# Attention and a ternary feed-forward on one core: v's eighth staging tile, first statistics and u's transposes moved

## The edit

The eighth tile of v in the first stage (V = 7) is staged in `stg[:, 1, 0]` rather than in `vsg[:, 1]`; the first later user of that buffer (Q = 17) waits for its store. In the first pair the statistics of the next rows, their gathering and the logarithm come one part later. In the last pair u's transposes and the copy to `ut` move from the sixth and seventh part to the second (`d == 1`), and the wait for the copy moves from the last tile's first transposition to the sixth tile's second one. After the last pair, the post-processing of that pair and two other pieces change places with the rows and the low-rank factor in the programs of PE, ACT and VectorE.

```diff
@@ -260,6 +260,10 @@
 
             return stp[:, (Q + 6) % STG] if Q < 16 else stg[:, Q % 2]
 
+        def stage_v(V):
+
+            return stg[:, 1, 0, :].bitcast(F32) if V == 7 else vsg[:, V % 2, :]
+
         def stored(e, Q):
 
             if Q < 16:
@@ -350,7 +354,7 @@
                 for r in range(RING):
                     e.wait_ge((s_vb if t else s_va)[r], 16 * ((last - 1 + (last - 1 + r) % 2) // 2 + 1))
             e.dma_start(vsc[b % 2, :, :, t, :].rearrange("q p d -> p q d"),
-                        vsg[:, V % 2, :].rearrange("p (q d) -> p q d", q=NP)).then_inc(s_vsg[V % 2], 16)
+                        stage_v(V).rearrange("p (q d) -> p q d", q=NP)).then_inc(s_vsg[V % 2], 16)
 
         def sync_store(e, T):
 
@@ -798,7 +802,7 @@
                 e.wait_ge(s_rln, 2 * (NPAIR - NP + i) + 2)
             elif u4:
                 e.wait_ge(s_tt, u4 - 1 if m == 3 else u4)
-            if i == 7 and m == 0:
+            if i == 6 and m == 1:
                 e.wait_ge(s_w2v, 2)
             else:
                 tile_read(e, 24 * B - 1)
@@ -808,7 +812,7 @@
 
         def pe_low_rank_u(e):
 
-            e.wait_ge(s_tt, 28)
+            e.wait_ge(s_tt, 25)
             e.wait_ge(s_w2v, 1)
             for g in range(2):
                 t = e.transpose(ps[:, 6, g * 128:(g + 1) * 128], us[:, 8 * g:8 * g + 8, :].rearrange("p t r -> p (t r)"),
@@ -919,7 +923,7 @@
                         pe_ternary(e, P - (NPAIR - NP) - 1, TERNARY.index(d))
                     if P == NPAIR - 1 and d >= 6:
                         pe_ternary(e, NP - 1, d - 6)
-                    if P == NPAIR - 1 and d == 5:
+                    if P == NPAIR - 1 and d == 1:
                         pe_low_rank_u(e)
                     if d == 5 and P + 1 < NPAIR:
                         pe_shift(e, flag, P + 1)
@@ -942,8 +946,8 @@
             pe_turn_rows(e, 0, 2)
             pe_low_rank_weights(e, 3)
             pe_turn_rows(e, 0, 3)
+            pe_low_rank(e, 0)
             pe_post(e, NPAIR - 1, 3)
-            pe_low_rank(e, 0)
 
             for n in range(NB2):
                 for i in range(16):
@@ -1012,12 +1016,15 @@
                 elif Q >= 18:
                     stored(e, Q - 2)
                     e.wait_ge(s_qx, Q - 1)
+                elif Q == 17:
+
+                    e.wait_ge(s_vsg[1], 16 * 4)
                 e.activation(stage(Q)[:, 0, :], ps[:, bk, :], ACT.Copy).then_inc(s_qh, 1)
             else:
                 V = 4 * C + i - 8
-                if V >= 2:
+                if V >= 2 and V != 7:
                     e.wait_ge(s_vsg[V % 2], 16 * (V // 2))
-                e.activation(vsg[:, V % 2, :], ps[:, bk, :], ACT.Copy, scale=TINY).then_inc(s_v, 1)
+                e.activation(stage_v(V), ps[:, bk, :], ACT.Copy, scale=TINY).then_inc(s_v, 1)
 
         def act_exp(e, P, k, c):
             gg = 16 * P + k
@@ -1150,7 +1157,7 @@
                     if d == 5:
                         act_sum_ln(e, P, 0)
                         act_sum_exp(e, P, 0)
-                    if d == 2 and P % 4 == 0 and part_of(P):
+                    if d == (2 if P else 3) and P % 4 == 0 and part_of(P):
                         act_part_ln(e, w)
                     act_posts(e, P, d, 0)
                     act_exp(e, P, k, 1)
@@ -1182,9 +1189,9 @@
             act_turn_rows(e, 0, 2)
             act_low_rank_weights(e, 3)
             act_turn_rows(e, 0, 3)
+            act_low_rank(e, 0)
             act_post(e, NPAIR - 1, 4, 0)
             act_post(e, NPAIR - 1, 4, 1)
-            act_low_rank(e, 0)
             act_post(e, NPAIR - 1, 6, 1)
             for n in range(NB2):
                 for i in range(16):
@@ -1553,10 +1560,10 @@
                             dve_low(e, 24 + 3 * P + d // 2, TILE_BANK[d // 2])
                         if (d, half) in ((2, 1), (4, 0), (6, 0)) and more:
                             dve_bound(e, 24 + 3 * P + d // 2 - 1)
-                        if (d, half) == (0, 1) and P < 4 * (NC - 3) - 3:
+                        if (d, half) == (0 if P else 1, 1) and P < 4 * (NC - 3) - 3:
                             dve_part_stats(e, P)
                         if P % 4 == 0 and part_of(P):
-                            if (d, half) == (1, 0):
+                            if (d, half) == (1 if P else 2, 0):
                                 dve_part_gather(e, w)
                             if (d, half) == (4, 0):
                                 dve_part_newton(e, w)
@@ -1576,7 +1583,7 @@
                             dve_turn_ternary(e, tile - 1, TERNARY.index(d))
                         if tile == NP - 1 and d >= 6 and half == 1:
                             dve_turn_ternary(e, tile, d - 6)
-                        if P == NPAIR - 1 and (d, half) == (6, 0):
+                        if P == NPAIR - 1 and (d, half) == (1, 1):
 
                             e.wait_ge(s_w2p, 1)
                             e.wait_ge(s_sc, n_half(16 * (NPAIR - 2) + 15, 1))
@@ -1601,12 +1608,12 @@
             dve_low_rank_weights(e, 1)
             dve_turn_rows(e, 0, 1)
             dve_turn_ternary(e, 7, 2)
+            dve_turn_rows(e, 0, 2)
+            dve_low_rank_weights(e, 2)
+            dve_turn_rows(e, 0, 3)
             dve_post(e, NPAIR - 1, 1, 0)
-            dve_low_rank_weights(e, 2)
-            dve_turn_rows(e, 0, 2)
+            dve_low_rank_weights(e, 3)
             dve_turn_ternary(e, 7, 3)
-            dve_turn_rows(e, 0, 3)
-            dve_low_rank_weights(e, 3)
             dve_low_rank(e, 0)
             dve_post(e, NPAIR - 1, 5, 1)
             dve_post(e, NPAIR - 1, 7, 1)
```

## The program it belongs to

```python
# x: (8, 1024, 512), 16 heads of 32; LN is a layer norm without weights
q, k, v = split(LN(x) @ w_qkv)
a = softmax(q1 k1^T / sqrt(32)) - lam * softmax(q2 k2^T / sqrt(32))   # q, k halved per head
out = a @ v                                    # (8, 16, 1024, 32)
out_n = out / rms(out) * norm_w * 0.2
x = x + out_n.reshape(b, H * s, HD).transpose(0, 2, 1).reshape(b, s, e) @ wo
# feed-forward: w is replaced by its ternary form times a row scale
y = LN(x)
h = bitlinear(y, w_fc) + gate * (y @ v.T @ fast_b.T @ u.T)    # u: 2048 x 16, v: 16 x 512 (not attention's v)
x = x + bitlinear(relu(h) ** 2, w_proj)
```

## Baseline

| | before |
|---|---|
| median of three runs | 3849.42 us |
| the profiled execution's own time | 3850.31 us |
| its span in the trace | 3848.6 us |
| mean granted TensorE clock | 0.996 of full speed |
| PE busy | 3768.8 us (98%) |
| VectorE (DVE) busy | 3179.5 us (83%) |
| ScalarE (ACT) busy | 2824.3 us (73%) |
| chain that ended last | PE 82%, ACT 10%, issue 3%, DVE 3%, DMA 1% |

### Its profile

One profiled execution on the slowest core, in us unless ns is written; L12 is line 12 of the kernel. 1 busy time (PEld: TensorE's weight loads), 2 busy tenths in 40 slices (PEclk: granted clock), 3 DMA queues, 4 the chain that ended last, 5 costly groups with the idle time before them and its releaser, 6 DMA issues.

```text
span 3848.6 us, 57684 instructions
## 1 busy us (share of the span) xinstructions
PE 3768.8 (98%) x21960; PEld 2071.8 (54%) x21960; DVE 3179.5 (83%) x3072; ACT 2824.3 (73%) x3681; POOL 25.3 (1%) x28
## 2 busy tenths in 40 slices
PE   8899999999999999999999999999899999999999
PEld 6344444444444444444444444333388888888887
DVE  5899999999999999999999999999855555555554
ACT  3889889899998988988988988989733333333333
POOL 0000000000000000000000000000100000000000
PEclk9999999999999999999999999999999999999999
DMA  6534444444444443443444334444100101011010
GB/s 193 113 91 95 97 100 92 96 100 94 99 97 92 99 99 93 97 104 91 92 100 97 89 88 103 95 94 87 36 31 22 44 22 44 23 34 33 23 44 22
DMA packets 213108, 304.70 MB, mean 79 GB/s; under 512 B 90352, under 2 KB 110832, under 8 KB 212272
## 3 DMA queue, kind: packets, MB, share of 16 engines
q1 hardware_dynamic: 212656, 300.31, 32.6%
q10 hardware_dynamic: 128, 0.03, 0.0%
HBM read 180.72 MB, written 117.44 MB: 77 GB/s over the span
## 4 chain that ended last, share of the span: by engine, by line
PE 82%; ACT 10%; issue 3%; DVE 3%; DMA 1%; SPq 0%; ACTq 0%; DVEq 0%
PE ps L650 19%; PE ps L625 14%; PE ps L751 12%; PE ps L732 12%; PE ps L561 9%; ACT pr L1037 6%; PE ps L708 5%; PE ps L564 3%; PE ps L674 3%; DVE acc L1384 2%; PE ps L737 2%; ACT xin L990 1%; ACT rl L1043 1%; ACT rl L1047 1%; PE ps L785 1%
## 5 line engine op out<-in xcount | busy, mean ns | idle before, releaser
L1037 ACT ACTIVATE pr<-ps 128x1024 f32<-128x1024 f32 x2048 | 1982.5, 1030 | 238.7 <-PE ps L625 233.1
L1384 DVE TENSOR_TENSOR acc<-acc,pr 128x2048 f32<-128x2048 f32 x752 | 1719.5, 2287 | 49.0 <-ACT pr L1037 19.6
L650 PE MATMUL ps<-pr,vst 128*32 128x512 f32 x8192 | 1016.9, 600 | 0.0
L625 PE MATMUL ps<-qst,kst 50*128 50x512 f32 x4096 | 806.5, 461 | 46.6 <-ACT pr L1037 41.7
L625 PEld LDWEIGHTS ps<-qst,kst 50*128 50x128 f32 x4096 | 342.4, 184 | 726.4 <-ACT pr L1037 540.1
L1195 ACT ACTIVATE rb<-ps,scf 128x512 f32<-128x512 f32 x256 | 176.2, 688 | 388.7 <-PE ps L737 388.7
L650 PEld LDWEIGHTS ps<-pr,vst 128*32 128x32 f32 x8192 | 208.9, 109 | 432.8 <-issue 422.5
L751 PE MATMUL ps<-tP,hh_ 128*128 128x512 f32 x1024 | 404.5, 395 | 1.7 <-DVE hl_ L1621 1.7
L732 PE MATMUL ps<-yh,tT 128*128 128x512 f32 x1024 | 405.3, 396 | 0.0
L732 PE MATMUL ps<-yl,tT 128*128 128x512 f32 x1024 | 399.9, 391 | 0.0
L1619 DVE TENSOR_TENSOR sb<-rb 128x512 f32<-128x512 f32 x256 | 176.9, 691 | 269.5 <-ACT rb L1195 267.8
(11 more groups left out here) (169 smaller groups left out, 3455.2 us busy)
## 6 DMA issues: line engine op xcount, KB each, us to landing
qst<-q_scratch SPq DMA_DIRECT2D x128, 256.0 KB, 4.7
kst<-k_scratch SPq DMA_DIRECT2D x128, 256.0 KB, 7.2
q_scratch<-stg SPq DMA_DIRECT2D x112, 256.0 KB
k_scratch<-stg SPq DMA_DIRECT2D x112, 256.0 KB
v_scratch<-vsg SPq DMA_DIRECT2D x64, 256.0 KB, 3.0
qst<-q_scratch SPq DMA_DIRECT2D x128, 128.0 KB, 5.1
kst<-k_scratch SPq DMA_DIRECT2D x128, 128.0 KB, 7.8
vst<-v_scratch SPq DMA_DIRECT2D x128, 128.0 KB, 4.7
```

Of the source, the lines that this page charges most:

```text
L625: ins = e.matmul(ps[:, 2 * c + hh, :], kst[rows, r, j, t * 128:(t + 1) * 128], qst[rows, r, j, c * 512:(c + 1) * 512], start=True, stop=True)
L650: ins = e.matmul(ps[32 * c4:32 * c4 + 32, 4 + j, :], vst[:, r, t, 32 * hh:32 * hh + 32], pr[:, sl, c, hh, :], start=(t == 0), stop=(t == 7 ...
L1037: e.activation(pr[:, sl, c, :, :], ps[:, 2 * c:2 * c + 2, :], ACT.Exp, scale=SCALE).then_inc(s_exp, 1)
L1384: e.tensor_tensor(acc[:, j, :], old, new, ALU.add).then_inc(s_add, 1)
```

## Timing with the edit

The edit hardly moved the run time (-0.15%).

The changed kernel takes 3843.86 us (median of 20 runs, 3840.95 to 3845.87) against 3849.44 us before (20 runs): 5.6 us less, ratio 0.9985 with a 95% interval of 0.9978 to 0.9991. The profiled execution spans 3842.3 us (3848.6 before).

What follows compares the result with a forecast made beforehand. Savings ahead of long PE-bound stretches were taken to reach the end whole: 3 + 0.5 + 2.5 + 2 + 0.5 = 8.5 us, so 3849.4 - 8.5 = 3840.9 us, range 3836.5 to 3845.5.

Steps and rivals of the forecast that it cites:

- the earlier first score: First pair: v's eighth tile copied without waiting for a store, first score near 98.5 us, held by shift rows; about 3 us saved.
- matmuls spared the low clock: First pair: a shorter PE pause may spare some of the slow matmuls behind it; counted as 0.5 us.
- what is saved there reaches the end whole: All three changed places lie ahead of long PE-bound stretches, so savings at each should reach the end whole.
- the later statistics only let VectorE's first add go ahead: First pair: moving the statistics later only lets VectorE's first add go ahead; no separate size given.
- The last pair: No PE wait for the copy of u's transposes: PE gains about 2.7 us, VectorE's adds limit it to 2.5 us.
- 2 us for the order: After the last pair: the low-rank product no longer waits 1.98 us behind VectorE's two ot operations and a cast.
- 0.5 us for the clock: After the last pair: perhaps 0.5 us more from the clock, beyond the removed wait.
- The feared stall: Last pair: late u copy stalls PE at the sixth tile's second transposition, time near 3852 us; slower given 0.04.

## Review

### Why the prediction was right in its range and wrong at the start

**What made the kernel faster.** Of the 5.6 us nearly all comes from two places near the end of attention. In the last pair PE used to wait 2.69 us for the copy of u's transposes before it turned the last weight tile, and its clock fell behind that wait; with the transposes alone moved to the pair's second part the stretch from the last row sums to the feed-forward's first down product shrank by 3.1 us (44.94 to 41.87). Behind the last pair the low-rank product used to wait for work that could come later; with the new order alone the same stretch shrank by 2.9 us through the order. Together they make 38.89 us of 44.94 in the changed kernel's trace: 6.05 us, as against 6.0 from the two parts alone.

The times agree, but are too coarse to size the parts: with the transposes alone the kernel took 3846.36 us and with the new order alone 3844.34 us, where the kernel before took 3848.20 us beside them (ratios 0.9993, 0.9983 to 1.0002, and 0.9990, 0.9980 to 0.9999). The sizes also hang on how long the clock stays low behind the old wait: with the change at the start alone, which leaves the end as it was, the same stretch took 44.29 us, and against that trace the changed kernel gains 5.4 us.

**Step by step.**

- The prediction gave the first pair 3 us for the earlier first score and 0.5 us for matmuls spared the low clock. The first score did come 2.5 us sooner, held up by the landing of the shift rows, as forecast. The half microsecond came in this trace, since the clock behind the pause was low for some 3 to 4 us instead of some 7: the last exponentials ahead of the first row sum were 2.95 us ahead. In four other traces with the same early start it was low for some 7 us, and they were 2.3 to 2.5 us ahead. But the second pair was only 0.14 us ahead: this is the step that failed, the sentence that what is saved there reaches the end whole.
- It said that the later statistics only let VectorE's first add go ahead. That add did come sooner, by 1.7 us against the same kernel with the statistics back in their old part, but on balance the move cost time, for which the prediction had no term. In the old part the 2.47 us cost little: before, they fell in time in which VectorE had no add to do, and with the early start they put off its first add only; one part later they stand between adds, and at the first row sum PE waits 1.03 us for the last add. From the exponentials just ahead to the row sum's logarithm the lead falls from 2.95 to 1.71 us with the statistics late (2.28 to 1.19 in a second trace), and only from 2.42 to 2.39 us with them back, and from 2.47 to 2.45 us with two adds halved instead.
- The rest of the lead goes at the fall of the granted clock to 0.5 (1.2 GHz) near 140 us, in the second pair. In the changed kernel PE had been busy 9.06 of the 11 us ahead of it, with pauses of at most 0.89 us; sixteen products then took 3.09 instead of 1.92 us, and 1.6 us of lead were gone. The prediction had no term for it. It also happened in one of three traces with the old start and stayed away in one of five with the new one, at a like busy time (9.05 of 11 us), so what decides it stays open, as does whether the new start makes it likelier. The Trainium skill, "TensorE: Matmul & The Clock Gate", Part 1 on the clock gate, says of the slow matmuls at a kernel's start that their number is "run-variable". A later fall varies in these traces too: with the same program up to there the clock fell in two and stayed in one.
- The last pair was put at 2.5 us, out of a PE wait of 2.69 us and VectorE's idle time of about 3 us; it gave 3.02 us against the trace of before and 1.7 us against the trace with the change at the start alone, in which the clock behind the same wait was low for a shorter time; the prediction had no term for the clock there. VectorE did bound the gain, as forecast: PE's last products with v in the pair started 6.0 us sooner (2756.16 instead of 2762.16 us), VectorE's adds ended only 3.2 us sooner. The stretch after it was put at 2 us for the order and 0.5 us for the clock; it gave 1.99 us up to the low-rank product and 0.94 us behind it, since that product no longer runs into the low clock (its eight matmuls took 1.96 us instead of 2.74 until the next instruction of PE).
- The feared stall at the second transposition of the last tile but one (`i == 6`, called the sixth in the forecast) did not come: the copy of u ran at 2727.79 us, and the transposition at 2728.60, at the place it had before (2728.81).

So 8.5 us were forecast and 5.6 measured: by these traces the end gave 5.95 us where 5.0 were forecast, and the 3.5 us of the start were nearly all missing. The time lies in the range, and within 0.2% of before, where the forecast leaned to more than 0.2%. That the two errors offset each other in part is luck: the prediction gave no reason for the surplus at the end, which shrinks to 0.4 us against the trace with the change at the start alone.

The start in itself gained nothing that can be measured: with it alone the kernel took 3848.42 us, ratio 0.9997 (0.9988 to 1.0007). Its worth in a trace is 1.2 to 1.7 us at the first row sum, less 1.6 us where the clock falls. The times cannot settle terms of this size, since the first stage alone differs by up to 3.3 us between traces; events counted from a common instruction do.

### What to carry to other kernels

A wait that is taken away is worth what the next engine in line leaves of it: before work is put later, look whether it stood in an engine's idle time, where it cost nothing, and what it will stand in front of. Operations that nothing waits for belong behind the last one that a pause of the main engine ends on: moving two VectorE operations and a cast behind the rows was worth about as much here as taking away a wait of 2.7 us. Lead gained early in a chain that two engines share need not arrive; follow it event by event, counted from an instruction ahead of the change. And measure the old code in more than one trace: the same unchanged end took 44.94 us in one and 44.29 us in another.

### What the hardware showed

- The granted clock of PE fell to 0.5 for some 3 to 4 us near 140 us in five of eight traces, and cost 1.6 us each time (1.57 to 1.64). In the changed kernel PE was busy 9.06 of the 11 us ahead, with no pause over 0.89 us.
- Behind PE's wait of 2.7 us in the last pair the granted clock fell to 0.5 in three of three traces, for some 3 to 4 us in two and some 7 us in one; the stretch around it took 17.56 and 17.62 us, and 18.98 us. Without the wait it did not fall there in five of five traces (15.95 to 15.97 us).
- The four loads of 8 KB each that bring the shift rows took 3.4 to 4.6 us from issue to landing beside the large stores and loads, so they, and not the copy of v, set the first score once that copy was free.
